# A mixture-of-experts / state-space / mixture-of-experts kernel: the down projection as plain fp32 products, and layer one in four groups instead of five

**Profile.** One profiled execution on the slowest core, in us unless ns is written; L12 is line 12 of the kernel. 1 busy time (PEld: TensorE's weight loads), 2 busy tenths in 40 slices (PEclk: granted clock), 3 DMA queues, 4 the chain that ended last, 5 costly groups with the idle time before them and its releaser, 6 DMA issues. The chain is left out here.

```text
span 1211.2 us, 23784 instructions
## 1 busy us (share of the span) xinstructions
PE 1041.8 (86%) x6351; PEld 875.6 (72%) x6351; DVE 900.1 (74%) x2706; ACT 769.7 (64%) x1989; POOL 628.9 (52%) x885
## 2 busy tenths in 40 slices
PE   3479999999998989898999999897768999999930
PEld 3358888888876878687877777786547888888820
DVE  6767778879754778686887888577968776888842
ACT  4446755555658787878787877867645665555510
POOL 2685475777033333232333226561570678878876
PEclk9989999999999999898999989998988999999965
DMA  9536374455250000000000001010441344555532
GB/s 278 172 120 223 126 213 140 153 151 153 75 176 20 18 18 19 14 18 14 19 14 20 17 9 38 29 38 3 149 152 50 114 121 134 146 156 153 142 102 70
DMA packets 134718, 114.44 MB, mean 94 GB/s; under 512 B 15808, under 2 KB 118720, under 8 KB 134464
## 3 DMA queue, kind: packets, MB, share of 16 engines
q1 hardware_dynamic: 114464, 68.84, 19.0%
q0 software_dynamic: 16384, 33.59, 9.3%
q10 hardware_dynamic: 3744, 10.50, 2.5%
HBM read 52.90 MB, written 59.97 MB: 93 GB/s over the span
## 5 line engine op out<-in xcount | busy, mean ns | idle before, releaser
L711 POOL DMA_INDIRECT x_dispatched<-xn_sb,row x256 | 252.2, 985 | 179.8 <-issue 70.4
L1108 POOL TENSOR_TENSOR x_skip<-tok,d_skip 128x256 f32<-128x256 f32 x64 | 44.7, 699 | 275.4 <-DVE y L1549 157.3
L451 POOL DMA_INDIRECT f_y_in<-y_dispatched,row x160 | 152.2, 951 | 52.8 <-POOL cleared L423 30.0
L451 POOL DMA_INDIRECT y_in<-y_dispatched,row x96 | 97.8, 1019 | 68.5 <-ACT shared L1331 43.7
L1163 PE MATMUL bank<-xT_high,wc_high 128*128 128x512 f32 x256 | 124.3, 485 | 6.3 <-DVE xT_low L261 3.2
L1163 PE MATMUL bank<-xT_low,wc_high 128*128 128x512 f32 x256 | 102.3, 400 | 0.0
L1163 PE MATMUL bank<-xT_high,wc_low 128*128 128x512 f32 x256 | 101.5, 396 | 0.0
L855 ACT ACTIVATE f_sg<-banks 128x512 f32<-128x512 f32 x84 | 49.0, 583 | 79.5 <-PE banks L827 79.5
L855 ACT ACTIVATE e_sg<-banks 128x512 f32<-128x512 f32 x80 | 47.0, 587 | 79.6 <-PE banks L827 79.6
L881 DVE TENSOR_TENSOR f_hf<-f_sg,banks 128x512 f32<-128x512 f32 x84 | 56.4, 671 | 51.9 <-ACT f_sg L855 41.0
L847 PE MATMUL bank<-shared,f_hh 128*128 x326 | 87.4, 344 | 0.0
(11 more groups left out here) (295 smaller groups left out, 3376.3 us busy)
## 6 DMA issues: line engine op xcount, KB each, us to landing
f_xr<-x_dispatched SPq DMA_DIRECT2D x79, 128.0 KB
y_dispatched<-f_yr SPq DMA_DIRECT2D x79, 128.0 KB
kept_xr<-x_dispatched SPq DMA_DIRECT2D x76, 128.0 KB
y_dispatched<-e_yr SPq DMA_DIRECT2D x76, 128.0 KB
w_split<-shared ACTq DMA_DIRECT2D x8, 768.0 KB
shared<-w_split SPq DMA_DIRECT2D x8, 768.0 KB, 6.4
x_sb<-in_x_dram SPq DMA_DIRECT2D x8, 512.0 KB, 7.0
x_dispatched<-xn_sb,row POOLq DMA_INDIRECT x256, 2.4
```

Source lines behind the costliest of these rows:

```text
L451: nc.gpsimd.indirect_dma_start(out=self.y_in[n % 4][k][:], out_offset=None, in_=self.rows[t], in_offset=bass.IndirectOffsetOnAxis(ap=row[k ...
L711: nc.gpsimd.indirect_dma_start(out=xd_dram[g.x_home], in_=xn_sb[:, t, :], in_offset=None, out_offset=bass.IndirectOffsetOnAxis(ap=row[k][: ...
```

**Starting point.**

- three executions: 1214.68, 1212.25, 1217.04 us
- span of the profiled execution: 1211.2 us, 23784 instructions; its median time stands 3.5 us above this span
- PE / DVE / ACT / POOL busy: 1041.8 / 900.1 / 769.7 / 628.9 us
- layer one, pairs 0 to 83: first L825 at 56.9, last pair's at 333.7 us
- mixer: from about 341 to 905 us
- layer two, pairs 0 to 79: first L825 at 912.8, last pair's at 1155.7 us
- L847 + L848, both layers: 638 + 638 products, 170.1 + 142.0 us
- L889 (DVE), L875 (ACT), both layers: 109.9 us x164, 62.2 us x164
- the chain that ended last: PE 16%, issue 3%, POOL 3%, DVE 2%, DMA 1% of the span

**Computes.**

```python
x = x + 0.5 * ffn(layernorm(x))       # layer one, mixture of 8 experts
x = x + mixer(layernorm(x))           # a causal state-space mixer, sequence by sequence
x = x + 0.5 * ffn(layernorm(x))       # layer two, the same weights

def ffn(xt):
    logits = xt @ router_w.T                       # 8 experts
    topk_vals, topk_idx = top_k(logits, 2)
    g = sigmoid(topk_vals); g = g / (g.sum(-1) + 1e-10)
    for e in range(8):
        ge = sum(where(topk_idx == e, g, 0))
        h = silu(xt @ w_gate[e]) * (xt @ w_up[e])  # 128 -> 256
        out = out + ge[:, None] * (h @ w_down[e])  # 256 -> 128
```

**Patch.** In both layers the down product is made of plain fp32 products, without a split; the weights in SBUF and their split copy in DRAM get shorter by 256 columns for each expert. With it go `hidden_low`, `out_low` and the parts of `high` and `low` that split the down weights; `out_rows` becomes a copy. The output rows get four buffers instead of two. Layer one has four groups (8, 12, 20, 24 tiles; 80 pairs) instead of five (8, 8, 12, 16, 20; 84 pairs). Groups 0 to 2 are placed ahead of or at the start of the pairs, group 3 beside them from step 11. The memset behind each indirect DMA and the pace of one tile per pair stay.

```diff
-WROW = 4 * H + 4 * D
+WROW = 4 * H + 2 * D
+YB = 4
-X_HOMES = (16, 20, 16, 24)
-Y_HOMES = (8, 16, 16, 16, 24)
-LAYER1 = groups_of((8, 8, 12, 16, 20), (0, 1, 2, 0, 1), (0, 1, 2, 3, 4))
-LAYER2 = groups_of((24, 16, 16, 8), (3, 1, 2, 0), (4, 1, 2, 0))
+X_HOMES = (24, 16, 20, 8)
+Y_HOMES = (8, 16, 20, 24)
+LAYER1 = groups_of((8, 12, 20, 24), (0, 1, 2, 0), (0, 1, 2, 3))
+LAYER2 = groups_of((24, 16, 16, 8), (0, 2, 1, 3), (3, 2, 1, 0))
-            FILLS = [(0, 0, 23), (1, 0, 23), (2, 0, 31), (0, 23, 39), (1, 23, 47), (3, 0, 55), (2, 31, 39)]
+            FILLS = [(0, 0, 23), (1, 0, 31), (2, 0, 47), (0, 23, 55), (1, 31, 39), (3, 0, 23)]
...
-                down = w[:, DOWN:].rearrange("p (c k d) -> p c k d", c=2, k=2)
-                nc.scalar.activation(down[:, :, 0, :], down[:, :, 1, :].bitcast(fp32), ACT.Copy).then_inc(self.s_high, 1)
...
-                nc.vector.tensor_tensor(down[:, :, 1, :], down[:, :, 1, :].bitcast(fp32), down[:, :, 0, :].bitcast(fp32),
                                         ALU.subtract).then_inc(self.s_split, 1)
...
             def down(self, pe, i):
-                pe.wait_ge(self.s_hl, i + 1)
+                pe.wait_ge(self.s_hT, i + 1)
...
                     for c in range(2):
-                        at = DOWN + c * 2 * D
-                        pe.matmul(to, self.hh[i % 2][:, 2 * u + c, :], w[:, at:at + 2 * D], start=(c == 0), stop=False)
-                        last = pe.matmul(to[:, 0:D], self.hl[i % 2][:, 2 * u + c, :], w[:, at:at + D], start=False, stop=(c == 1))
+                        at = DOWN + c * D
+                        last = pe.matmul(to, self.hT[i % 2][:, 2 * u + c, :], w[:, at:at + D].bitcast(fp32),
+                                         start=(c == 0), stop=(c == 1))
...
-            def hidden_high(self, act, i):
+            def hidden_copy(self, act, i):
...
-                nc.scalar.activation(self.hh[i % 2][:, 0:n, :], b_h[:, 0:n * P].rearrange("p (u f) -> p u f", f=P), ACT.Copy
-                                     ).then_inc(self.s_hh, 1)
+                nc.scalar.activation(self.hT[i % 2][:, 0:n, :], b_h[:, 0:n * P].rearrange("p (u f) -> p u f", f=P), ACT.Copy
+                                     ).then_inc(self.s_hT, 1)
...
-                nc.vector.tensor_tensor(self.yr[i % 2][:, 0:n, :], both[:, 0:n, 0, :], self.yl[i % 2][:, 0:n, :], ALU.add
-                                        ).then_inc(self.s_y, 1)
+                nc.vector.tensor_copy(self.yr[i % YB][:, 0:n, :], self.out_bank(i)[:, 0:n * D].rearrange("p (u d) -> p u d", d=D)
+                                      ).then_inc(self.s_y, 1)
...
-            for g, start, stages in zip(LAYER1[3:], (4, 17), (EVEN, WIDE)):
-                beside.append(Beside(r, g, g.index, g.first, g.index, start, stages))
+            late = LAYER1[3]
+            beside.append(Beside(r, late, late.index, late.first, late.index, 11, EVEN))
-            STATS = range(3, 3 + 7)
-            MOMENTS = {1: (0, 1, 2), 2: (10, 11, 14)}
+            STATS = range(2, 2 + 6)
+            MOMENTS = (8, 9, 10)
...
-                        if i in (8, 10):
-                            setup.load_x(sp, 6 if i == 8 else 7)
+                        if i in (4, 5):
+                            setup.load_x(sp, 6 if i == 4 else 7)
...
                         if i in STATS:
-                            g = LAYER1[4]
-                            if i == STATS[0]:
-                                loaded(g)
...
+                            at = late.first + 4 * (i - STATS[0])
+                            dve.wait_ge(setup.s_x[at // CT], 16)
+                            r.stats(dve, c, range(at, at + 4), late.first)
```

More of the change, by code:

```diff
@@ L778, in store @@
                 sp.wait_ge(self.s_y, i + 1)
-                need(sp, self.s_yo[i % 2], 16 * (i // 2))
-                sp.dma_start(self.rows(yd_dram[self.group[i].y_home], i), self.yr[i % 2][:, 0:self.live(i), :]).then_inc(self.s_yo[i % 2], 16)
+                need(sp, self.s_yo[i % YB], 16 * (i // YB))
+                sp.dma_start(self.rows(yd_dram[self.group[i].y_home], i), self.yr[i % YB][:, 0:self.live(i), :]).then_inc(self.s_yo[i % YB], 16)
             def wait_stored(self, eng, pairs):
-                for i in range(2):
-                    eng.wait_ge(self.s_yo[i], 16 * ((pairs + 1 - i) // 2))
+                for i in range(YB):
+                    eng.wait_ge(self.s_yo[i], 16 * ((pairs + YB - 1 - i) // YB))
             def registers(self, pe, i):
@@ L831, in turn_h @@
                 pe.wait_ge(self.s_hf, i + 1)
[L832 removed]
+                need(pe, self.s_hT, i)
                 for u in range(self.live(i)):
@@ L1137, in _ @@
                     first_rows.load(sp, r)
-                    for e, read, count in ((4, s_tk, TILES), (5, s_g, TILES), (6, s_mid, TILES), (7, s_y, TILES)):
-                        sp.wait_ge(read, count)
-                        if e == 6:
-                            sp.wait_ge(s_y, TILES - CT + 2)
+                    for e, read in ((4, s_tk), (5, s_tk), (6, s_g), (7, s_mid)):
+                        sp.wait_ge(read, TILES)
                         weights(e)
@@ L1875, in _ @@
                             s.act(act, i)
-                        if i in (6, 10):
-                            setup.fill(act, 3 if i == 6 else 4)
+                        if i == 6:
+                            setup.fill(act, 3)
                         if i >= 6 and i % 8 == 6 and i // 8 < E:
@@ L1931, in _ @@
                             s.dve(dve, c, i)
-                        if i == -3:
-                            loaded(LAYER1[3])
-                            r.stats(dve, c, range(LAYER1[3].first, LAYER1[3].end), LAYER1[3].first)
                         if i in STATS:
-                            g = LAYER1[4]
-                            if i == STATS[0]:
-                                loaded(g)
-                            at = g.first + 3 * (i - STATS[0])
-                            r.stats(dve, c, range(at, min(at + 3, g.end)), g.first)
-                        for n in (1, 2):
-                            g = LAYER1[2 + n]
-                            s = slice(0, g.tiles)
-                            if i == MOMENTS[n][0]:
-                                r.aggregate(c, s)
-                            if i == MOMENTS[n][1]:
-                                r.first_guess(dve, c, g.first, s)
-                            if i == MOMENTS[n][2]:
-                                r.refined(dve, c, s)
+                            at = late.first + 4 * (i - STATS[0])
+                            dve.wait_ge(setup.s_x[at // CT], 16)
+                            r.stats(dve, c, range(at, at + 4), late.first)
+                        s = slice(0, late.tiles)
+                        if i == MOMENTS[0]:
+                            r.aggregate(c, s)
+                        if i == MOMENTS[1]:
+                            r.first_guess(dve, c, late.first, s)
+                        if i == MOMENTS[2]:
+                            r.refined(dve, c, s)
                         if i == -3:
@@ L2021, in _ @@
                 def _(pool):
-                    setup.wait_filled(pool, 6)
+                    for part in (4, 5):
+                        setup.wait_filled(pool, part)
                     for g in LAYER2[2:]:
```

47 lines of the change are left out of this document (12 added, 35 removed).

**Predicted.** PE's work bounds layer one, 176 indirect DMAs behind DVE's row numbers layer two. Layer one 4.0 plus layer two 3.3 gives 7.3 us: span 1211.2 to 1203.9, median 3.5 above, 1207.4 us; range 1192 to 1220.

**Effect.** Run time went down by 1.1%.

The changed kernel takes 1202.99 us (median of four executions, 1200.56 to 1207.74) where the kernel before takes 1213.47 beside it (1211.94 to 1217.04): ratio 0.989, interval 0.985 to 0.994. Sent again it gave 0.992 (0.990 to 0.995). The forecast was 1207.4. The profiled execution, the slowest of its four, has a span of 1205.8 us and a time of 1207.7.

What follows compares the result with a forecast made beforehand.

Steps and rivals of the forecast that it cites:

- Bound of layer two: Layer two: 176 indirect DMAs in a row, started by DVE's row numbers; first scatter 3.3 us earlier (0 to 3.6).
- The late start: Start of layer one: bigger groups and fill delay pair 0 by 10.6 us (5 to 14), mostly given back by step 11.
- Two waits: Layer one: PE meets group 2's scatters at pair 28, a tie, then waits 15.5 us for group 3's at pair 52.
- The tie at pair 28: Layer one: group 2's scatters landed and loaded at 156, PE wanting them at 155; the pair starts at 160.
- Rival A: Layer one: scatters keep ahead, so 15.5 + 3.5 us at pair 52 are not lost; 1188.4 us; chance 0.18.
- B: Layer one: late start not made up, step 28 at 176.8 instead of 160; 1224 us; chance 0.20.
- D: Whole kernel: removed work was hidden everywhere and the start costs what the groups save; 1214.7 us; chance 0.12.
- term (b): Last steps of layer one: the chain from silu to add gets two links shorter, twice; 1.5 us gained (0 to 3).
- The down product: PE, both layers: plain fp32 saves 0.04 us a pair, 2 us over layer one; hidden by POOL in layer two.
- Rival C: Down product: 512 columns against 384 set its time, 0.31 us a half, 0.30 us more a pair; 1238 us; chance 0.05.
- In the steady pairs that is worth nothing: neither engine is last: Steady pairs: operations removed from DVE and ACT gain 0 us; they count only at layer two's start and layer one's end.
- so the four pairs fewer (12 us) and the stall ... are paid out again: Layer one: four pairs fewer (12 us) and the removed x stall (9 us) are lost at the start and new wait.

Runs made afterwards that it cites:

- fill_behind_loads: Changed kernel with the third zero fill issued behind the first four pair loads, without its wait for the third low half; ratio 0.994 to the kernel before.
- short_memset: Changed kernel with GpSimd's memset behind an indirect DMA clearing 8 columns in place of 192; ratio 0.978 to the kernel before.
- late_group_earlier: Changed kernel with the late group's routing four pairs earlier (from step 7, not 11; statistics in three steps, not six); 1200.03 us, ratio 0.986 to the kernel before.

**Why the prediction was right, and where it was not.**

- **Bound of layer two** (176 indirect DMAs in a row, started by VectorE's row numbers): right. 2.5 us earlier against pair 0 in the profile, 3.2 against pair 2; forecast 3.3. The DMAs themselves took 261.4 us, before 262.1.
- **The late start**: forecast pair 0 at 67.5, row numbers at 50.3, fill landed at 64.5; measured 68.1, 50.5, and PE's turn at 65.3. The 11.2 us are made up by step 11, which starts at 102.5 (forecast 101; before 106.7), where x comes early and VectorE has less to do. With the groups alone x comes early too, and step 11 starts at 111.5: the work that left VectorE and the two more output buffers make up 9 us here.
- **Two waits**: pair 28 forecast at 160, measured 161.9; POOL idle 13, measured 13.9; PE's wait 15.5, measured 17.1; pair 52 at 250.7, measured 251.1; last pair 331.2, measured 330.0. Half clock behind the hole, as the earlier trace rows had it, for about 5 us behind the turn at 245.4 where 7 were taken. The tie at pair 28 is one: fill_behind_loads (an earlier start) and short_memset (earlier scatters) each leave it at 162. That pair 52 hangs on the row numbers and the scatters behind them late_group_earlier and short_memset show. Rival A failed on the wait, B on pair 28, D on the parts, which are far from nothing.
- **The end of layer one**, term (b): forecast 1.5 us, measured 0.9 (from the last pair's first product to the mixer's first product behind layer one 6.7 us, before 7.6).
- **The down product**: a pair of layer two is 2.94 us in the median from pair 20 on, before 2.97 (forecast 0.04 less); in layer one 2.96, before 2.97. PE's timeline in layer two:

```profile
1044.94 0.38 PE L806 MATMUL bank<-ident,kept_xr 128*128 128x128 f32 x2
1045.16 1.06 PE L839 MATMUL bank<-shared,e_hT 128*128 x8
1045.97 0.48 PE L817 MATMUL banks<-shared,e_xh 128*128 x1
```

The eight records (four halves) take 0.81 us, 0.20 for a half; most of what they gain over the 0.95 before (four times's 0.235) goes into a later start, 0.22 us behind the turn where it was 0.13. Rival C wanted 0.31 for a half and pairs of 3.27; it is out. The Trainium skill ("FP8 and Floating Point Precision", TensorE Precision Notes) has true fp32 take four passes through the array. Four times 128 columns at the granted 2.4 GHz are an estimate of 0.21 us by that page, and the 0.20 here is near it. What failed in rival C is the step from there to a dearer product: the split form, with 384 columns, took 0.24, more than its columns.

- **The step that failed** is "In the steady pairs that is worth nothing: neither engine is last", and with it "so the four pairs fewer (12 us) and the stall ... are paid out again". VectorE is last in single steps that have other work on it, and its removed operation is worth 8 to 9 us of layer one with five groups (last pair 320.5 to 328.9; from pair 0 on 9.1). The groups by themselves don't break even, they lose 15. The net came out right because the changed kernel's timeline was worked out from periods in which the freed VectorE was already in (3.05 us a step, no wait behind its moments), and compared with the old timeline as a whole. Taken apart, as the prediction did in words, it gave each part the wrong sum: in layer one 2 us gained (3.5 with (b)) and about 0, in place of 13 gained and 15 lost. That the two errors cancel is in part the timeline's merit and in part luck: no term of the forecast says that the groups cost less where VectorE is free, which here is 5 to 8 us (15 lost with the split products, 7 to 9.5 with the plain ones).
- **The time about the span**: I added 3.5 us for the median above the span. The changed kernel's executions stand 1.9 us above their own spans, and differ among themselves by more than either. Span against span, 1203.9 was forecast and 1205.8 measured: layer one 3.7 us shorter, layer two 3.3, and the mixer 1.7 longer, which is within what it does by itself. The median, 2.8 us under that span, is lower by the other executions, so that 1202.99 stands 4.4 us under 1207.4 says nothing of a mechanism.

**What to carry to other kernels.**

A mean of busy shares (77% for VectorE in layer one) says nothing of an engine that is last in a few steps only: where side work is dealt out to pairs, look at the longest steps and see who ended their waits, before costing a removed operation at nothing. When a change has two parts, forecast each against the kernel before, not only the two together; here the better half alone (1.3% faster) was hidden behind a loss, and neither was the cheapest gain at hand. In a chain of indirect DMAs with something between them, that something is on the path: 0.14 us less behind each took 11 us off the last stage's chain, and the whole kernel gained 18 us by it, more than by the change. It was not 176 times 0.14: only 146 of them have a memset behind them, which would be 20 us, and from there on the pace of one tile per pair and longer waits for transfers took its place.

**What the runs showed of the hardware.**

- A memset on POOL of 128x8 takes 0.12 to 0.13 us, of 128x192 0.27, and the difference comes off the interval of two scatters one for one where nothing else holds them (1.50 to 1.36 us).
- A plain fp32 product of 128 columns on 128x128 weights takes 0.20 us from start to start in a row of them, the split form (256 and 128 columns of fp32r) 0.24 us.
- Two executions of the same kernel can part in the granted clock. The changed kernel in its two profiles, at the same place of the mixer (PE waits 3.07 us for ACT in both), windows of 10 us:

```profile
430.00:440.00 10.00, 6.96 (x29) 5.50 (x29) 5.00 (x14) 7.26 (x21) 3.97 (x5) 0.74 0.05 13
440.00:450.00 10.00, 10.00 (x53) 8.19 (x51) 5.48 (x15) 8.08 (x26) 3.25 (x4) 0.92 0.05 13
```

```profile
420.00:430.00 10.00, 6.93 (x34) 5.09 (x33) 7.31 (x27) 9.97 (x19) 2.92 (x3) 1.00 0.03 7
430.00:440.00 10.00, 10.00 (x64) 8.40 (x63) 5.84 (x15) 8.98 (x28) 2.72 (x3) 1.00 0.07 20
```

The first went through part of both windows at 1.2 GHz (0.74, 0.92), the second stayed at 2.4. Over the whole mixer the granted clock is 0.952 in the first and 0.957 in the second, by an estimate (the share that is missing times the length) 3 of the 7.6 us by which they differ; where the rest lies is not shown. The mixers of this study go from 573 to 584 us, more than the change is worth, which is why each step above is read inside its stage.
